# Mamba tower kernel: u*B of 12 states on TensorE in pairs of row tiles, five banks in the ring, last unit split by state

## The chip, the cores and the metric

The kernel runs on the 8 cores of one Trainium2 chip. Each core works alone on 4 of the 32 images (16 tokens each, so 64 token columns) with all the weights; nothing is exchanged between cores. The time is the device time of the slowest core in microseconds (us), and the median of the runs counts.

## The reference

Patches of 16x16 pixels become 16 tokens of width 192. Four Mamba layers follow, then a layer norm, a mixture of 8 experts with the top 2 used, and a last norm. The change touches the Mamba layers alone. One layer does, for 384 channels, 16 states, and rank 12 of dt:

```
xin, z = split(x @ inw.T)                    # 2 * 384
xc  = silu(causal_conv4(xin) + convb)
dt, Bs, Cs = split(xc @ xpw.T)               # 12, 16, 16
dt  = softplus(dt @ dtw.T + dtb)
dA  = exp(dt[..., None] * A)                 # channel x state, per token
dBu = (dt * xc)[..., None] * Bs[:, None, :]  # u = dt * xc, times B
h_t = dA_t * h_(t-1) + dBu_t                 # over the 16 tokens of an image
y   = sum over states of h_t * C_t + xc * Dp
out = (y * silu(z)) @ outw.T ; x = layernorm(out) * g + b + x
```

## The kernel before

On a core the 384 channels lie as 3 groups (C) of 128 partitions, and the 64 token columns (NTOK) of the 4 images stand side by side, so an array over channels and tokens is 128x192 (CT = 192). The 16 states are cut into 8 units of 2 states; an array of one unit is 128x384. Every engine has its own list of instructions, and the engines meet only through semaphores. For the scan stage of a layer the order on each engine is written out by hand in tuples at the top (lines 50 to 58), with one letter for a step and a number for the unit:

- ScalarE (ACT_ORDER): D = decay (lines 687 to 701), dA = exp(dt*A); for the units of DTA_ACT as six activations of one state and one channel group each, for the others as one activation over dt*A, which GpSimd has made. V = u_copy (line 703), the copy of the transposed u from PSUM. [...]
- GpSimd (POOL_ORDER): A = times_A (line 1060), dt*A. C = times_C (line 1068), h*C.
- VectorE (DVE_ORDER): B = times_B (line 843), u*B into a bank of PSUM. S = scan (line 854), the recurrence of one unit, reading dA and dBu. C = times_C (line 863), h*C.
- TensorE (PE_ORDER): P = outer (line 431), u*B by matmul: u is transposed (u_transposes, line 424) so that tokens are the contraction, and multiplied with Bd, for each state a diagonal matrix of B made by diag_B (line 1053). Y = y_sum (line 468): two matmuls by the identity for each unit, which add h*C of its two states into psY.

u*B of units 0 to 3 is made by VectorE and of units 4 to 7 by TensorE. A unit's u*B lies in one bank of PSUM. `ring` has three banks, psX2, psZ and the second bank of psB, taken in turn in the order of the scans (dBu, line 243); the fourth and later ones wait until the scan three before has read its bank. B and C of all states are spread over the partitions by B_rows and C_rows into psB and psC.

The scans run in the order 0, 1, 7, 4, 6, 2, 5, 3. VectorE does h*C of units 7 and 3, GpSimd that of the other six. After the last scan (unit 3) come its h*C, its part of the sum (Y, 3), then gate_y (line 873), the multiplication by silu(z), out_proj, and the norm (norm_stats, centre, norm_diag, norm_out).

An fp32 matmul stands in the profile as two TensorE records. keep_busy and add_zeros (lines 523 to 532) issue matmuls of zeros, whose counts stand in BUSY (line 82); "abs" are two of them ahead of softplus_sum, "uT" two behind y_skip. gain_rows (line 491) makes the norm's gain in psO between the first and second Y, and gain_copy (line 713) is ScalarE's last step of the stage. In the last layer residual_transposes (line 515) stands in place of gain_rows and writes to psO.

Of the kernel before, what the change touches and what calls it, by code (L numbers as in the profile page):

```python
# [16 lines left out]
LAYERS = 4  # L17
D = 192
DI = 384
NST = 16  # L20
# [3 lines left out]
B = 32  # L24
BC = B // CORES
NTOK = BC * T
C = DI // 128
# [22 lines left out]
DTA_ACT = (0, 3, 5)  # L50
ACT_ORDER = (("D", 0), ("D", 1), ("V", 0), ("K", 0), ("K", 1), ("D", 7), ("K", 5), ("D", 4), ("D", 2), ("K", 4),
             ("K", 2), ("K", 6), ("D", 6), ("D", 5), ("D", 3))
DVE_ORDER = (("B", 0), ("B", 1), ("S", 0), ("S", 1), ("S", 7), ("S", 4), ("C", 7), ("B", 2), ("S", 6), ("S", 2),
             ("S", 5), ("B", 3), ("S", 3), ("C", 3))
POOL_ORDER = (("A", 1), ("A", 4), ("A", 7), ("A", 2), ("C", 0), ("A", 6), ("C", 1), ("C", 4), ("C", 6), ("C", 2),
             ("C", 5))
PE_ORDER = (("P", 7), ("P", 4), ("P", 6), ("Y", 0), ("P", 5), ("Y", 7), ("Y", 1), ("Y", 4), ("Y", 6), ("Y", 2),
             ("Y", 5), ("Y", 3))
# [10 lines left out]
NB_PE = NST - NB_DVE  # L69
# [7 lines left out]
CONV_ORDER = ((0, 0), (1, 0), (2, 0), (1, 1), (3, 0), (2, 1), (1, 2), (3, 1), (2, 2), (3, 2))  # L77
CONV_DVE = units_of(CONV_ORDER, 0)
# [3 lines left out]
BUSY = dict(tok=12, tok_T=1, in_first=2, x_proj=0, abs=2, softplus=1, uT=2, norm=3, in_proj=1, hT=15, logits=4)  # L82
# [5 lines left out]
def tower_program(nc, patches, tok_w, tok_b, in_w, xp_w, dt_w, out_w, lngb, gtok, smalls, a_log,  # L88
# [8 lines left out]
    with ctx:  # L97
# [67 lines left out]
        BT = sb("BT", [NTOK, NB_PE])  # L165
# [57 lines left out]
        bT_out = psO[0:NTOK, 0:NB_PE]  # L223
        uT_out = psO[0:NTOK, 0:C * 128].rearrange("p (c n) -> p c n", c=C)
        ring = (psX2, psZ, psB[:, 1, :])
# [20 lines left out]
        def by_state(ap, i):  # L246
            return ap.rearrange("p (c n t) -> p c n t", c=C, n=NU[i])
# [8 lines left out]
        zeros_set, dtw_zero, low_set, rows_set, pads_set, misc_set, dA_zero = sem("zeros_set"), sem("dtw_zero"), sem("low_set"), sem("rows_set"), sem("pads_set"), sem("misc_set"), sem("dA_zero")  # L256
# [41 lines left out]
        with nc.Block() as block:  # L298
# [49 lines left out]
            def _(pe):  # L348
# [57 lines left out]
                def b_tokens(l):  # L406

                    for c in range(C):
                        mm = pe.matmul(bT_out, xc[:, c, 0:NTOK], xpw_sb[:, l, c, 2 * NST + NB_DVE:3 * NST],
                                       start=(c == 0), stop=(c == C - 1))  # L410
                    mm.then_inc(bT_mm, 1)
# [12 lines left out]
                def u_transposes(l):  # L424
                    pe.wait_ge(u_done, l + 1)
                    pe.wait_ge(BT_done, l + 1)
# [746 lines left out]
```

## Time and profile before

| | us |
|---|---|
| median of 3 runs (lowest, highest) | 134.06 (134.04, 134.14) |
| the profiled execution | 134.5 |
| its span, core 5, the slowest | 132.7 |
| spans of the other cores | 131.0 to 132.3 |
| busy: TensorE matmul, VectorE, ScalarE, GpSimd | 119.1, 83.4, 67.4, 55.9 |
| layers 0, 1, 2, 3: first dt instruction on VectorE starts at | 17.77, 41.09, 64.39, 87.69 |

The span is from the first to the last instruction of the slowest core; 1.8 us of the profiled execution lie around it. In the rows below PE is TensorE's matmuls, PEld its weight loads, DVE VectorE, ACT ScalarE, POOL GpSimd. L475 is line 475 of the kernel before. Times are microseconds, unless a row's column says ns.

### The profile page before, as it was taken

To read this page: it belongs to the slowest core of one execution; us is meant where nothing else is said; L and a number is where in the kernel's file an instruction comes from. 1 tells how busy PE (TensorE), PEld (TensorE's weight loads), DVE (VectorE), ACT (ScalarE), POOL (GpSimd) and SP (SyncE) were. 2 spreads that over 40 slices of the span, in tenths; PEclk is the share of its full clock that TensorE was granted. 3 is DMA by queue.
4 is the path that set the end of the run, shared out by engine and by line. 5 is a ranking of instruction groups with operands and counts; after the bars stand their busy time and mean duration, and the time that the engine had idled before them with its cause. 6 is when DMAs were issued, how large, how long until landed. Compare 5 with 4: busy or idle time off the path is not lost.

```text
span 132.7 us, 2564 instructions; the slowest of 8 cores (131.0 to 132.7 us)
## 1 busy us (share of the span) xinstructions
PE 119.1 (90%) x877; PEld 86.8 (65%) x877; DVE 83.4 (63%) x214; ACT 67.4 (51%) x199; POOL 55.9 (42%) x85
## 2 busy tenths in 40 slices
PE   6789988997999799799979979997999999999960
PEld 2249768884976788497678849767974434646840
DVE  6626379964737996463799746379974569816121
ACT  3005878913685891268589126859811165508101
POOL 7001589940158995015799502579950000000000
PEclk9999999999999999999999999999999999999997
DMA  2996997000049799999999999700000000000000
GB/s 77 226 200 97 257 258 186 10 0 0 5 135 216 185 207 214 303 294 249 276 279 276 272 273 278 208 27 0 0 0 0 0 5 0 0 0 0 5 0 15
DMA packets 8068, 16.70 MB, mean 126 GB/s; under 512 B 1948, under 2 KB 4440, under 8 KB 8056
## 3 DMA queue, kind: packets, MB, share of 16 engines
q1 hardware_dynamic: 7256, 16.22, 48.7%
q10 hardware_dynamic: 800, 0.32, 1.3%
q8 instruction: 7, 0.11, 0.3%
q14 instruction: 5, 0.04, 0.1%
HBM read 16.49 MB, written 0.05 MB: 125 GB/s over the span
## 4 chain that ended last, share of the span: by engine, by line
PE 76%; ACT 8%; DVE 6%; DMA 5%; issue 2%; SPq 0%; DVEq 0%
PE psY L475 18%; PE psY L617 6%; DMA tokw_sb<-in_tok_w_dram 5%; PE psX L442 5%; PE psY L526 4%; PE psZ L366 4%; PE psO L487 4%; ACT dA L694 3%; PE psC L366 3%; PE psB L442 3%; PE psX L402 3%; PE psC L597 2%; PE psB L597 2%; PE psZ L442 2%; PE psX L419 2%
## 5 line engine op out<-in xcount | busy, mean ns | idle before, releaser
L475 PE MATMUL psY<-hs,ident 128*128 128x192 f32 x128 | 24.2, 338 | 0.1
L1073 POOL TENSOR_TENSOR hs<-hs,Cb 128x384 f32<-128x384 f32 x24 | 23.3, 996 | 0.0
L475 PEld LDWEIGHTS psY<-hs,ident 128*128 128x128 f32 x128 | 20.3, 189 | 2.1 <-POOL hs L1073 0.8
L694 ACT ACTIVATE dA<-dt,na_sb 128x60 f32<-128x60 f32 x72 | 17.8, 330 | 4.9 <-DVE dt L840 4.9
L526 PE MATMUL psY<-zeros 128*128 128x512 bf16 x58 | 17.6, 417 | 1.0 <-DVE zeros L905 1.0
L1064 POOL TENSOR_TENSOR dtA<-dt,na_sb 128x384 f32<-128x384 f32 x20 | 16.6, 850 | 1.7 <-POOL BCs L1049 1.7
L860 DVE TENSOR_TENSOR_SCAN hs<-dA,psX 128x384 f32<-128x384 f32 x12 | 11.2, 937 | 0.5
L860 DVE TENSOR_TENSOR_SCAN hs<-dA,psZ 128x384 f32<-128x384 f32 x12 | 11.3, 943 | 0.4
L700 ACT ACTIVATE dA<-dtA 128x360 f32<-128x360 f32 x20 | 9.5, 496 | 2.6 <-POOL dtA L1064 2.3
L526 PEld LDWEIGHTS psY<-zeros 128*128 128x128 bf16 x58 | 5.7, 107 | 6.6 <-issue 3.0
L1082 POOL TENSOR_TENSOR xTb<-xT,lngb_sb 96x128 f32<-96x128 f32 x4 | 1.6, 395 | 17.2 <-DVE xT L903 17.2
L723 ACT ACTIVATE lnv<-mv,veps_col 64x1 f32<-64x1 f32 x3 | 0.9, 294 | 15.6 <-DVE mv L882 15.6
L617 PE MATMUL psY<-wo_sb,hs 128*64 128x192 f32 x96 | 8.5, 329 | 0.0
L860 DVE TENSOR_TENSOR_SCAN hs<-dA,psB 128x384 f32<-128x384 f32 x8 | 7.5, 941 | 0.1
L776 ACT ACTIVATE dA<-hb 128x384 f32<-128x384 f32 x8 | 4.1, 522 | 6.9 <-DVE hb L970 6.6
L617 PEld LDWEIGHTS psY<-wo_sb,hs 128*64 128x64 f32 x96 | 6.6, 137 | 1.3 <-issue 0.5
L731 ACT ACTIVATE lnv<-mv,eps_col 64x1 f32<-64x1 f32 x3 | 0.9, 294 | 12.1 <-DVE mv L882 12.1
L442 PE MATMUL psX<-Bd,uT 128*128 128x128 f32 x48 | 7.0, 281 | 0.0
L1090 POOL TENSOR_TENSOR xd<-xc,sm_sb 128x192 f32<-128x192 f32 x4 | 2.0, 511 | 11.2 <-ACT xc L667 11.2
L442 PEld LDWEIGHTS psX<-Bd,uT 128*128 128x128 f32 x48 | 6.0, 191 | 1.0 <-issue 1.0
L442 PE MATMUL psB<-Bd,uT 128*128 128x128 f32 x24 | 3.7, 291 | 3.3 <-ACT uT L705 2.4
L487 PE MATMUL psO<-outw_sb,yg 128*64 128x192 f32 x24 | 4.7, 331 | 1.5 <-DVE yg L877 1.5
(175 smaller groups left out, 231.7 us busy)
## 6 DMA issues: line engine op xcount, KB each, us to landing
wo_sb<-in_wo_dram SPq DMA_DIRECT2D x8, 576.0 KB, 15.4
wia_sb<-in_wi_dram SPq DMA_DIRECT2D x8, 288.0 KB, 14.3
inw_sb<-in_in_w_dram SPq DMA_DIRECT2D x3, 576.0 KB, 8.0
bi_sb<-in_bi_dram SPq DMA_DIRECT2D x2, 768.0 KB
wib_sb<-in_wi_dram SPq DMA_DIRECT2D x16, 96.0 KB, 13.8
outw_sb<-in_out_w_dram SPq DMA_DIRECT2D x4, 288.0 KB, 5.9
xpw_sb<-in_xp_w_dram SPq DMA_DIRECT2D x4, 192.0 KB
wia_sb<-in_wi_dram SPq DMA_DIRECT2D x8, 96.0 KB, 14.3
```

The lines of the kernel that those rows point to most:

```text
L366: return pe.matmul(dst, inw_sb[:, l % 2, k, e * 128:(e + 1) * 128], xT[:, l, k, :], start=(k == 0), stop=(k == 1))
L442: mm = pe.matmul(by_state(dBu(i), i)[:, c, :, :], uT[:, c, :], Bd[:, n0:n0 + NU[i], :], start=True, stop=True)
L475: mm = pe.matmul(y_in, ident[:, :], by_state(unit(hs, i), i)[:, :, n, :], start=False, stop=last, skip_group_check=True)
L487: mm = pe.matmul(psO[0:NTOK, 0:D], yg[:, c, :], outw_sb[:, l, c, :], start=(c == 0), stop=(c == C - 1))
L526: pe.matmul(bank[:, :], zeros[:, :], zeros[:, 0:1].to_broadcast([128, 512]), start=True, stop=True)
L597: mm = pe.matmul(up_bank[p % 2][half][o * NTOK:(o + 1) * NTOK, 0:HALF], hT[:, 0, 0:NTOK], wia_sb[:, 2 * p + o, half * HALF:(half + 1) * HA ...
L617: mm = pe.matmul(down[o * NTOK:(o + 1) * NTOK, :], hgT[:, p % 2, f, o * NTOK:(o + 1) * NTOK], wo_sb[:, 2 * p + o, f, :], start=(p == 0 and ...
L694: a = act.activation(seqs(by_state(unit(dA, i), i)[:, c, n, :])[:, :, 1:T], seqs(dt[:, c, :])[:, :, 1:T], ACT.Exp, scale=na_sb[:, l, c, U0 ...
L700: act.activation(seqs(unit(dA, i))[:, :, 1:T], seqs(unit(dtA, i))[:, :, 1:T], ACT.Exp).then_inc(dA_done, 1)
L860: dve.tensor_tensor_scan(unit(hs, i), unit(dA, i), dBu(i), 0.0, ALU.mult, ALU.add).then_inc(scan_done, 1)
L1064: pool.tensor_tensor(by_state(unit(dtA, i), i), dt[:, :, :].unsqueeze(2).to_broadcast([128, C, n, NTOK]), na_sb[:, l, :, n0:n0 + n].unsque ...
L1073: pool.tensor_tensor(by_state(unit(hs, i), i), by_state(unit(hs, i), i), Cb[:, m0:m0 + n, :].unsqueeze(1).to_broadcast([128, C, n, NTOK]), ...
```

## The change

Units 2 to 7 (12 states) get their u*B from TensorE, units 0 and 1 from VectorE. u is transposed by six matmuls in place of three transposes, so that uT holds it twice, in partitions 0 to 63 and 64 to 127; Bd and BT hold the first unit of each pair (2,3), (4,5), (6,7) in the upper half of the partitions and the second in the lower. outer_pair issues for each channel group one matmul from rows 0 to 63 and one from rows 64 to 127, into two banks. The ring has five banks, with psO and the first bank of psC added; a pair that uses psC waits until ScalarE has copied C of units 0 to 3. The C copies go in three groups in place of six units. The scans run in the order 0, 1, 3, 2, 5, 4, 6, 7. The last unit, 7 (SPLIT), lies state by state, is scanned in two instructions and multiplied by C in two, and each state's matmul of the sum waits for its own. VectorE does h*C of units 5, 6 and 7, GpSimd that of 0, 1, 3, 2, 4. gain_rows stands ahead of softplus_sum, in place of the two matmuls of zeros there (kept in the last layer), and gain_copy ahead of ScalarE's list. residual_transposes stands after out_proj and writes to psZ. BUSY["uT"] is 1.

```
 NU = (2,) * 8
 UNITS = len(NU)
 U0 = tuple(sum(NU[:i]) for i in range(UNITS))
-DTA_ACT = (0, 3, 5)
-ACT_ORDER = (("D", 0), ("D", 1), ("V", 0), ("K", 0), ("K", 1), ("D", 7), ("K", 5), ("D", 4), ("D", 2), ("K", 4),
-             ("K", 2), ("K", 6), ("D", 6), ("D", 5), ("D", 3))
-DVE_ORDER = (("B", 0), ("B", 1), ("S", 0), ("S", 1), ("S", 7), ("S", 4), ("C", 7), ("B", 2), ("S", 6), ("S", 2),
-             ("S", 5), ("B", 3), ("S", 3), ("C", 3))
-POOL_ORDER = (("A", 1), ("A", 4), ("A", 7), ("A", 2), ("C", 0), ("A", 6), ("C", 1), ("C", 4), ("C", 6), ("C", 2),
-             ("C", 5))
-PE_ORDER = (("P", 7), ("P", 4), ("P", 6), ("Y", 0), ("P", 5), ("Y", 7), ("Y", 1), ("Y", 4), ("Y", 6), ("Y", 2),
-             ("Y", 5), ("Y", 3))
+DTA_ACT = (0, 4, 7)
+PE_PAIRS = ((2, 3), (4, 5), (6, 7))
+CB_GROUPS = ((0, 1), (2, 3), (4,))
+ACT_ORDER = (("D", 0), ("V", 0), ("D", 1), ("D", 3), ("K", 0), ("K", 1), ("D", 2), ("D", 5), ("K", 2), ("D", 4),
+             ("D", 6), ("D", 7))
+DVE_ORDER = (("B", 0), ("B", 1), ("S", 0), ("S", 1), ("S", 3), ("S", 2), ("S", 5), ("C", 5), ("S", 4), ("S", 6),
+             ("C", 6), ("S", 7), ("C", 7))
+POOL_ORDER = (("A", 1), ("A", 3), ("A", 2), ("A", 5), ("C", 0), ("C", 1), ("A", 6), ("C", 3), ("C", 2), ("C", 4))
+PE_ORDER = (("P", 0), ("P", 1), ("P", 2), ("Y", 0), ("Y", 1), ("Y", 5), ("Y", 3), ("Y", 2), ("Y", 6), ("Y", 4),
+            ("Y", 7))
...
-NB_PE = NST - NB_DVE
+NB_PE = (NST - NB_DVE) // 2
...
+SPLIT = SCAN_ORDER[-1]
+SCANS = UNITS + NU[SPLIT] - 1
+YC_DVE = len(HC_DVE) + NU[SPLIT] - 1
...
-BUSY = dict(tok=12, tok_T=1, in_first=2, x_proj=0, abs=2, softplus=1, uT=2, norm=3, in_proj=1, hT=15, logits=4)
+BUSY = dict(tok=12, tok_T=1, in_first=2, x_proj=0, abs=2, softplus=1, uT=1, norm=3, in_proj=1, hT=15, logits=4)
...
-        bT_out = psO[0:NTOK, 0:NB_PE]
-        uT_out = psO[0:NTOK, 0:C * 128].rearrange("p (c n) -> p c n", c=C)
-        ring = (psX2, psZ, psB[:, 1, :])
+        bT_out = psO[0:NTOK, 0:2 * NB_PE]
+        uT_out = psO[:, 0:C * 128].rearrange("p (c n) -> p c n", c=C)
+        ring = (psX2, psZ, psB[:, 1, :], psO, psC[:, 0, :])
...
-            return ap.rearrange("p (c n t) -> p c n t", c=C, n=NU[i])
+            return ap.rearrange("p (n c t) -> p c n t" if i == SPLIT else "p (c n t) -> p c n t", c=C, n=NU[i])
...
                 def u_transposes(l):
                     pe.wait_ge(u_done, l + 1)
-                    pe.wait_ge(BT_done, l + 1)
+                    pe.wait_ge(BT_done, 2 * (l + 1))
+                    if l < LAYERS - 1:
+                        pe.wait_ge(gain_done, l + 1)
                     for c in range(C):
-                        mm = pe.transpose(uT_out[:, c, :], u[:, c, :], ident[:, :])
+                        for h in range(2):
+                            mm = pe.matmul(uT_out[h * NTOK:(h + 1) * NTOK, c, :], u[:, c, :], ident[:, :],
+                                           start=True, stop=True, skip_group_check=True)
                     mm.then_inc(uT_mm, 1)
...
-                def outer(l, i):
-
-                    q = SCAN_ORDER.index(i)
-                    if l == 0:
-                        pe.wait_ge(rows_set, 2)
+                def outer_pair(l, j):
+
                     pe.wait_ge(uT_done, l + 1)
                     pe.wait_ge(Bd_done, l + 1)
+                    q = max(SCAN_ORDER.index(i) for i in PE_PAIRS[j])
+                    if q >= RING - 1:
+
+                        pe.wait_ge(Cb_done, len(CB_GROUPS) * l + 2)
                     if q >= RING:
-                        pe.wait_ge(scan_done, UNITS * l + q - RING + 1)
-                    n0 = U0[i] - NB_DVE
+                        pe.wait_ge(scan_done, SCANS * l + q - RING + 1)
                     for c in range(C):
-                        mm = pe.matmul(by_state(dBu(i), i)[:, c, :, :], uT[:, c, :], Bd[:, n0:n0 + NU[i], :],
-                                       start=True, stop=True)
+                        for h, i in enumerate(PE_PAIRS[j]):
+                            rows = slice(h * NTOK, (h + 1) * NTOK)
+                            mm = pe.matmul(by_state(dBu(i), i)[:, c, :, :], uT[rows, c, :], Bd[rows, 2 * j:2 * j + 2, :],
+                                           start=True, stop=True, skip_group_check=True)
                     mm.then_inc(dBu_mm, 1)
...
                     for n in range(NU[i]):
+                        if i == SPLIT and n > 0:
+                            pe.wait_ge(hC_dve, YC_DVE * l + HC_DVE.index(i) + 1 + n)
...
-                    keep_busy(BUSY["abs"])
+                    if l < LAYERS - 1:
+                        gain_rows(l)
+                    if l == LAYERS - 1:
+                        keep_busy(BUSY["abs"])
...
+                        dict(P=outer_pair, Y=y_sum)[step](l, i)
                     out_proj(l)
+                    if l == LAYERS - 1:
+                        residual_transposes()
...
-                def C_copy(l, i):
-                    act.wait_ge(C_mm, NST // NB * l + banks_to(i))
-                    m0 = sum(NU[j] for j in HC_POOL if j < i)
-                    act.activation(Cb[:, m0:m0 + NU[i], :].rearrange("p n t -> p (n t)"),
-                                   C_all[:, state_cols(U0[i], NU[i])], ACT.Copy).then_inc(Cb_done, 1)
+                    act.activation(uT[:, :, :], uT_out, ACT.Copy).then_inc(uT_done, 1)
+
+                def C_copy(l, g):
+                    i, n = CB_GROUPS[g][0], sum(NU[j] for j in CB_GROUPS[g])
+                    act.wait_ge(C_mm, NST // NB * l + banks_to(CB_GROUPS[g][-1]))
+                    act.activation(Cb[:, U0[i]:U0[i] + n, :].rearrange("p n t -> p (n t)"),
+                                   C_all[:, state_cols(U0[i], n)], ACT.Copy).then_inc(Cb_done, 1)
 
...
-                    dve.tensor_copy(BT[:, :], bT_out).then_inc(BT_done, 1)
+                    for h in range(2):
+                        rows = slice(h * NTOK, (h + 1) * NTOK)
+                        dve.tensor_copy(BT[rows, :].rearrange("p (q n) -> p q n", n=2),
+                                        bT_out.rearrange("p (q h n) -> p q h n", h=2, n=2)[:, :, h, :]
+                                        ).then_inc(BT_done, 1)
...
+                        j = [i in pair for pair in PE_PAIRS].index(True)
+                        dve.wait_ge(dBu_mm, len(P_ORDER) * l + P_ORDER.index(j) + 1)
+                    if i != SPLIT:
+                        dve.tensor_tensor_scan(unit(hs, i), unit(dA, i), dBu(i), 0.0, ALU.mult,
+                                               ALU.add).then_inc(scan_done, 1)
+                        return
+                    for n in range(NU[i]):
+                        cols = slice(n * CT, (n + 1) * CT)
+                        dve.tensor_tensor_scan(unit(hs, i)[:, cols], unit(dA, i)[:, cols], dBu(i)[:, cols], 0.0, ALU.mult,
+                                               ALU.add).then_inc(scan_done, 1)
...
+                    dve.wait_ge(Cb_done, len(CB_GROUPS) * (l + 1))
+                    if i == SPLIT:
+                        for m in range(n):
+                            dve.wait_ge(scan_done, SCANS * l + SCAN_ORDER.index(i) + 1 + m)
+                            h = by_state(unit(hs, i), i)[:, :, m, :]
+                            dve.tensor_tensor(h, h, C_all[:, state_cols(n0 + m, 1)].unsqueeze(1).to_broadcast([128, C, NTOK]),
+                                              ALU.mult).then_inc(hC_dve, 1)
+                        return
...
-                    pool.wait_ge(BT_done, l + 1)
-                    pool.tensor_tensor(Bd[0:NTOK, :, :], ident[0:NTOK, 0:NTOK].unsqueeze(1).to_broadcast([NTOK, NB_PE, NTOK]),
-                                       BT[:, :].unsqueeze(2).to_broadcast([NTOK, NB_PE, NTOK]),
+                    pool.wait_ge(BT_done, 2 * (l + 1))
+                    if l == 0:
+                        pool.wait_ge(misc_set, MISC)
+                    pool.tensor_tensor(Bd[:, :, :], ident2[:, :].unsqueeze(1).to_broadcast([128, NB_PE, NTOK]),
+                                       BT[:, :].unsqueeze(2).to_broadcast([128, NB_PE, NTOK]),
                                        ALU.mult).then_inc(Bd_done, 1)
```

## Rows read from the trace of the kernel before

**Rows 1.** Page of the slowest core.

```profile
span 132.7 us, 2564 instructions; the slowest of 8 cores (131.0 to 132.7 us)
```

**Rows 2.** Chain that ended last, layer 2, in order of time: start, length, what.

```profile
62.45 0.43 PE psY L526 x2
...
64.78 1.52 ACT dA L694 x6
...
67.11 0.94 PE psB L442 x6
68.05 0.67 PE psX L442 x6
...
71.01 0.47 PE psO L497 x4
...
71.48 5.02 PE psY L475 x28
```

**Rows 3.** Timeline of VectorE, layer 2: start, length, then idle before in brackets.

```profile
62.48 0.23 DVE L831 COPY BCf<-psB 128x64 f32<-128x64 f32 x1 [0.93 <-PE psB L396]
...
64.78 0.36 DVE L936 TENSOR_TENSOR u<-dt,xc 128x192 f32<-128x192 f32 x1
...
66.33 0.95 DVE L860 TENSOR_TENSOR_SCAN hs<-dA,psX 128x384 f32<-128x384 f32 x1
67.20 0.93 DVE L860 TENSOR_TENSOR_SCAN hs<-dA,psZ 128x384 f32<-128x384 f32 x1
68.16 0.95 DVE L860 TENSOR_TENSOR_SCAN hs<-dA,psB 128x384 f32<-128x384 f32 x1
...
69.87 0.53 DVE L869 TENSOR_TENSOR hs<-hs,psC 128x384 f32<-128x384 f32 x1
70.32 0.56 DVE L850 TENSOR_TENSOR psB<-u,psB 128x384 f32<-128x384 f32 x1
...
73.98 0.95 DVE L860 TENSOR_TENSOR_SCAN hs<-dA,psZ 128x384 f32<-128x384 f32 x1
...
74.97 0.55 DVE L869 TENSOR_TENSOR hs<-hs,psC 128x384 f32<-128x384 f32 x1
...
76.53 0.49 DVE L877 TENSOR_TENSOR yg<-psY,sz 128x64 f32<-128x64 f32 x3 [1.01 <-PE psY L475]
```

**Rows 4.** Timeline of TensorE's weight loads, layer 2.

```profile
63.43 0.30 PEld L419 LDWEIGHTS psX<-lnw,ident 128*128 128x128 f32 x2 [0.42 <-ACT lnw L685]
...
75.57 0.62 PEld L475 LDWEIGHTS psY<-hs,ident 128*128 128x128 f32 x4 [0.17 <-DVE hs L869]
```

**Rows 5.** Timeline of ScalarE, layer 2.

```profile
66.20 0.49 ACT L700 ACTIVATE dA<-dtA 128x360 f32<-128x360 f32 x1
66.59 0.47 ACT L705 ACTIVATE uT<-psO 64x384 f32<-64x384 f32 x1
66.97 0.42 ACT L710 ACTIVATE Cb<-psC 128x128 f32<-128x128 f32 x2
...
70.38 2.92 ACT L694 ACTIVATE dA<-dt,na_sb 128x60 f32<-128x60 f32 x12
```

**Rows 6.** Timeline of GpSimd, layer 2.

```profile
64.88 3.32 POOL L1064 TENSOR_TENSOR dtA<-dt,na_sb 128x384 f32<-128x384 f32 x4 [0.42 <-POOL BCs L1049]
...
69.12 0.82 POOL L1064 TENSOR_TENSOR dtA<-dt,na_sb 128x384 f32<-128x384 f32 x1
...
69.91 4.82 POOL L1073 TENSOR_TENSOR hs<-hs,Cb 128x384 f32<-128x384 f32 x5
```

**Rows 7.** Timeline of TensorE, layer 2.

```profile
65.22 0.49 PE L428 MATMUL psO<-ident,u 128*64 128x128 f32 x3
```

**Rows 8.** Groups by line and shape: count, busy us, mean ns of one, idle before.

```profile
L617 PE MATMUL psY<-wo_sb,hs 128*64 128x192 f32 x96 | 8.5, 329 | 0.0
...
L592 PE MATMUL psB<-wib_sb,hT 64*64 64x384 f32 x16 | 1.8, 508 | 0.0
```

**Rows 9.** Instructions of L475: ns least, median, most; first and last start.

```profile
L475 PE MATMUL psY<-hs,ident x128: 326/326/430, 22.6 to 99.5; 128*128 128x192 f32 x128
```

## Prediction: what the change does to the time

> **What bounds the kernel now.** I read the page first: a span of 132.7 us in a profiled execution of 134.5, so 1.8 us lie around it [rows 1]. Then I read the chain of waits in order of time. The four layers repeat to within 0.1 us, 23.3 us apart, so layer 2 stands for all four. From its u at 64.78 to the first yg at 76.53 are 11.75 us; in the other three it is 11.77, 11.75 and 11.76 [rows 2, 3]. This stretch is all that the change can shorten by much.
>
> The chain shows TensorE in most of it: 5.02 us of y sums in 28 records [rows 2]. That is only half of the truth. The timeline of VectorE shows no gap at all from u to the end of the last h*C at 74.97 + 0.55 = 75.52, and TensorE's weight loads for the last unit had to wait for exactly that (75.57, 0.17 idle, released by VectorE) [rows 3, 4]. From there to yg it is 76.53 - 75.57 = 0.96 us, two states in four records. GpSimd's last h*C ends at 69.91 + 4.82 = 74.73 [rows 6], and its unit is summed just before. So three engines end within a microsecond: VectorE first, TensorE with 28 * 0.165 = 4.6 us of sums in 5.0 right behind it, GpSimd third. A change that relieves VectorE alone soon meets the other two.
>
> **Prices.** On VectorE, start to start: a scan 67.20 - 66.33 = 0.87; a scan followed by the h*C of the same unit 74.97 - 73.98 = 0.99; an operation of 128x384 elements followed by another unit's 70.32 - 69.87 = 0.45. An operation of 128x192 lasts 0.36 against 0.55, so 0.19 less: 0.26 start to start [rows 3]. No half scan is in the trace. Its bounds are half of 0.87, 0.44, and the half plus the 0.12 by which a dependent pair is longer (0.99 - 0.87), 0.56; I take 0.46, near the lower end, because the two halves don't depend on each other.
>
> On TensorE a record of 128 columns takes 0.67 / 6 = 0.112, and the first group of six 0.94, so 0.27 more for start and end [rows 2]. A record of the sum takes (0.93 - 0.43) / 3 = 0.165, 0.93 being the last four less the 0.03 to yg and 0.43 the longest record [rows 4, 9].
>
> Do pairs of tiles run at once? The down projection alternates two column tiles: 8.5 / 96 = 0.089 a record of 192 columns, against 24.2 us in 128 records, 0.19, for the untiled sum (0.165 in a stream). The up projection's remainder uses four tiles of 64x64, two row halves times two column halves, into two banks: 1.8 / 16 = 0.11 for 384 columns, which at 0.165 for 192 would cost 0.33 alone [rows 8]. So row tiles overlap too, in two banks and on the same output partitions, as here. A pair of units is then 12 records in 0.67 us, with start and end 0.94. The other bound is no overlap: 12 * 0.112 = 1.34, with start and end 1.61. I take the first, by the rows of this very form.
>
> The longest record of a sum, one that follows other shapes or a pause, lasts 430 ns against the usual 326 [rows 9]. [...]
>
> **The change, followed from u at 64.78.**
>
> Ahead of u: the second BT copy on VectorE (not in the trace; between 0.1 and 0.25 us for a copy this small, the BCf copy being 0.23) falls in 0.93 us of idle time before BCf [rows 3]. Bd is now 384 elements on 128 partitions in place of 512 on 64 and costs GpSimd no more. gain_rows, 0.47, takes the place of two matmuls of zeros, 0.43 [rows 2]; the next fixed point is the weight load at 63.43, which waited 0.42 for lnw [rows 4], so the 0.04 vanish. gain_copy fits between lnw and dt on ScalarE. Price of all that 0; if the cover were gone, 0.2 a layer.
>
> Transposes: 12 records in place of 3, from 65.22 [rows 7]. Overlapped as column pairs they take 0.67, at the down projection's 0.089 they take 1.06; I take 0.84 (0.07 each): ready at 65.22 + 0.77 + 0.27 = 66.26.
>
> ScalarE: D0 is done at 64.78 + 1.52 = 66.30 as before [rows 2]. The u copy, which stood behind D1, can start at 66.29 and ends at 66.76 (0.47); D1 starts 0.39 later and is done at 67.17; D3 at 67.6; then K0 and K1 (256 columns each, between 0.27 for 128 and 0.47 for 384, so some 0.37) until 68.15; D2 68.55; D5 68.95; K2; D4 (1.42) until 70.5 [rows 5].
>
> GpSimd: four A until 68.20, C0 until 69.15, C1 70.1, A6 70.9, C3 71.9, C2 72.8, C4 73.8, at 0.96 each and 0.82 for A [rows 6]. One operation less than before. D6 waits for A6: 71.4, and D7 (six activations) ends at 72.9.
>
> TensorE: P0 from 66.80, done 67.74; P1 waits for K1 and starts at 68.2, done 69.1; P2 waits for the third scan.
>
> VectorE: S0 66.33 (set by D0, as now), S1 67.20, S3 68.07, S2 68.94, S5 69.81, C5 70.80, S4 71.25, S6 72.12, C6 73.11, S7 73.56 and 74.02, C7 74.48 and 74.74, end 75.10. Each input is there at least 0.3 us before, save D1 (0.03); S7's D7 has 0.7. Removed are two B (0.45, and 0.57 for the last, on which the next scan depends) and the 0.1 that the scan at 68.16 waited for TensorE; added are one C with its dependence (0.99 - 0.87 + 0.45 = 0.57) and 0.12 for the dependence of another. VectorE ends 0.42 earlier.
>
> The end of the sum: Y6 can load from 73.11 + 0.55 + 0.04 = 73.70. Y4 (C4 at 73.8) and Y7 follow without a gap: 12 records, of which four are the known 0.96 and eight cost 8 * 0.165 = 1.32, so yg at 75.98. The last half of C7 alone would allow 75.14 + 0.96 - 0.33 = 75.77, less. So TensorE's queue from C6 on sets the end, and the split brings only 0.1: unsplit, C7 would end near 75.1 too and yg come at 76.1. The gain is 76.53 - 75.98 = 0.55 us a layer.
>
> Behind yg nothing gets shorter. In the last layer residual_transposes, two records, go ahead of fifteen matmuls of zeros; at most 0.1 is lost there.
>
> Sum: 4 * 0.55 = 2.2 us. The profiled execution of 134.5 would be 132.3; the median of 134.06 lies 0.4 under it, and less 2.2 is 131.86. I say 131.8.
>
> **Rivals.**
>
> Row tiles don't overlap, column tiles do. A pair costs 1.61. P0 ends at 68.4, S3 starts 0.35 later, and the sums, for which TensorE is free only at 70.9, run through: 32 records from 70.9 end at 70.9 + 31 * 0.165 + 0.33 = 76.34. Gain 0.17 a layer: 133.4. Against it stands the 0.11 of rows 8.
>
> The u copy comes late. V stands ahead of D1 and D3, so whatever delays the transposes delays the scans. If the twelve records don't overlap (12 * 0.112), V starts at 66.75, D1 is done at 67.6, S1 slips 0.45, and the end moves to 76.43: gain 0.1 a layer, 133.7. For it: the two tiles read the same moving rows, which no row shows. Against: the down projection's pairs.
>
> No pair overlaps and TensorE becomes the bound (the slower side). Transposes until 66.75, P0 from 67.27 and three pairs of 1.34 in a row until 71.4, then 32 records of sums: 71.4 + 0.1 + 31 * 0.165 + 0.33 = 76.95, yg 0.4 later than now, 1.7 us in all: 135.7. It decides once P and Y together leave TensorE no gap before the last C, that is from some 0.8 us of extra work on. What speaks for it is that TensorE already sums for 5.0 of the last 5.1 us.
>
> The sum isn't TensorE's but VectorE's: if the steps of the sums are shorter than read, the end is the last half of C7, 75.77: gain 0.76, 131.0.
>
> **How the numbers follow.** Forecast (131.0 to 132.6) 0.60; row tiles serial 0.08; late u copy 0.10; no overlap, slower, 0.06; VectorE's end 0.05; and 0.11 for orders of the four engines that fit less well than my schedule, 0.07 of it with no change and 0.04 slower. The range 130.8 to 133.6 holds the forecast, VectorE's end, serial row tiles and part of the late copy. What a measurement of this kernel can tell from no change is 0.2%, 0.27 us. Faster: 0.60 + 0.08 + 0.10 + 0.05 = 0.83; the same 0.07; slower 0.06 + 0.04 = 0.10.
>
> **What would show it.** In the timeline after: outer products of 12 records in about 0.95 us (1.6: row tiles serial); the u copy at 66.3, relative to u 1.5 us; scans 0.87 apart from S0 to S5 without a wait; from Y6 to the last sum no gap on TensorE; yg 11.2 us after u, in place of 11.75. If VectorE shows waits for dA before S1, S6 or S7, my ScalarE schedule is wrong; if GpSimd's C4 ends after 74.3, its load is. A granted clock under 0.99 in a layer would spoil all of it.

## Result and the profile after

The changed kernel takes 132.66 us (median, 132.58 to 133.03) against 134.1 us of the kernel before in the same comparison: ratio 0.9886, 95% interval 0.9868 to 0.9904. It is faster by 1.4 to 1.5 us; 2.2 had been forecast. The profiled execution took 133.03 us against 134.5. One run of the kernel before in this comparison (137.1 us) and one of `best` below (137.31 us) were slow ones, some per cent longer than the rest; they count in the medians and not in the ratios.

VectorE in layer 2 of the changed kernel (timeline of core 7, columns as in [rows 3]; L863 is times_B, L875 and L880 scan, L892 and L896 times_C, L904 gate_y):

```profile
span 131.3 us, 2661 instructions; the slowest of 8 cores (129.8 to 131.3 us)
```

```profile
64.27 0.36 DVE L963 TENSOR_TENSOR u<-dt,xc 128x192 f32<-128x192 f32 x1
...
65.83 0.95 DVE L875 TENSOR_TENSOR_SCAN hs<-dA,psX 128x384 f32<-128x384 f32 x1
66.70 0.93 DVE L875 TENSOR_TENSOR_SCAN hs<-dA,psZ 128x384 f32<-128x384 f32 x1
67.55 0.93 DVE L875 TENSOR_TENSOR_SCAN hs<-dA,psB 128x384 f32<-128x384 f32 x1
68.39 0.93 DVE L875 TENSOR_TENSOR_SCAN hs<-dA,psO 128x384 f32<-128x384 f32 x1
69.24 0.93 DVE L875 TENSOR_TENSOR_SCAN hs<-dA,psC 128x384 f32<-128x384 f32 x1
70.30 0.55 DVE L896 TENSOR_TENSOR hs<-hs,psC 128x384 f32<-128x384 f32 x1
70.77 0.95 DVE L875 TENSOR_TENSOR_SCAN hs<-dA,psX 128x384 f32<-128x384 f32 x1
71.63 0.93 DVE L875 TENSOR_TENSOR_SCAN hs<-dA,psZ 128x384 f32<-128x384 f32 x1
72.69 0.55 DVE L896 TENSOR_TENSOR hs<-hs,psC 128x384 f32<-128x384 f32 x1
73.16 0.99 DVE L880 TENSOR_TENSOR_SCAN hs<-dA,psB 128x192 f32<-128x192 f32 x2
74.07 0.59 DVE L892 TENSOR_TENSOR hs<-hs,psC 128x192 f32<-128x192 f32 x2
75.56 0.49 DVE L904 TENSOR_TENSOR yg<-psY,sz 128x64 f32<-128x64 f32 x3 [0.89 <-PE psY L487]
```

Seven scans and two multiplies follow one another without a wait. The yg comes 75.56 - 64.27 = 11.29 us after u, where it took 11.75 before [rows 3]. The same difference, layer by layer: 11.70, 11.29, 11.29, 11.29 after; 11.77, 11.75, 11.75, 11.76 before. All eight cores agree to 0.02. From yg to the next u little moved: 11.57, 11.51, 11.50 after, 11.55 before. So nearly the whole gain is in this stretch, 1.46 us of it: 0.46 in each of three layers, and only 0.07 in the first. (The 0.05 in the second and third gap comes back under the order of the waits.)

TensorE, the first pair of row tiles (L452; the first two and the last two of its 12 records):

```profile
66.23 0.37 PE L452 MATMUL psO<-Bd,uT 64*128 64x128 f32 x1
66.23 0.37 PE L452 MATMUL psB<-Bd,uT 64*128 64x128 f32 x1
...
66.89 0.27 PE L452 MATMUL psO<-Bd,uT 64*128 64x128 f32 x1
66.89 0.27 PE L452 MATMUL psB<-Bd,uT 64*128 64x128 f32 x1
```

The two tiles run side by side: 66.89 + 0.27 - 66.23 = 0.93 us for the pair, 0.94 forecast.

The weight loads of TensorE in the same stretch (L452 are the outer products, L487 the sums), against [rows 4]:

```profile
69.14 0.19 PEld L452 LDWEIGHTS psZ<-Bd,uT 64*128 64x128 f32 x1
69.18 0.19 PEld L452 LDWEIGHTS psB<-Bd,uT 64*128 64x128 f32 x1
69.49 2.69 PEld L487 LDWEIGHTS psY<-hs,ident 128*128 128x128 f32 x16
72.36 0.62 PEld L487 LDWEIGHTS psY<-hs,ident 128*128 128x128 f32 x4 [0.18 <-POOL hs L1102]
73.30 1.92 PEld L487 LDWEIGHTS psY<-hs,ident 128*128 128x128 f32 x12 [0.32 <-DVE hs L896]
```

The last twelve records start when C6, the h*C of unit 6, is done (0.32 idle, released by VectorE) and run through: 75.56 - 73.30 = 2.26 us to yg, as the prediction had it (2.28). So TensorE's queue from C6 on sets the end, and C6 starts 0.09 later than forecast: 72.69 - 64.27 = 8.42 us after u against 8.33. What makes C6 late is in the two places where a multiply follows its own scan: 70.30 - 69.24 = 1.06 and 72.69 - 71.63 = 1.06, priced at 0.99.

The first layer has one line that the others don't have (VectorE, changed kernel, core 7):

```profile
25.57 0.93 DVE L875 TENSOR_TENSOR_SCAN hs<-dA,psZ 128x384 f32<-128x384 f32 x1
27.04 0.56 DVE L896 TENSOR_TENSOR hs<-hs,psC 128x384 f32<-128x384 f32 x1 [0.54 <-DVE hs L875]
```

Here C6 starts 1.47 us after its scan, 0.41 more than in the other layers. The releaser named is that scan, which had ended 0.54 earlier. The chain of waits calls most of it issue, which is time in which the engine waited for nothing that the profile shows:

```profile
24.71 1.80 DVE hs L875 x2
26.59 0.45 issue
27.04 0.57 DVE hs L896
```

Two questions follow. Why does the pair cost 1.06 us, and what holds C6 in the first layer?

### The profile page after: what moved, and what is told of

Its sections match the earlier page's. It is cut to its first block, busy times and chain, and to the rows that moved or that the text cites. A ratio compares the mean times of both kernels' runs of the same rounds, so it can differ in the third digit from the quotient of the medians.

```text
span 131.3 us, 2661 instructions; the slowest of 8 cores (129.8 to 131.3 us)
## 1 busy us (share of the span) xinstructions
PE 118.4 (90%) x935; PEld 85.4 (65%) x935; DVE 82.2 (63%) x222; ACT 66.0 (50%) x187; POOL 50.3 (38%) x79
## 4 chain that ended last, share of the span: by engine, by line
PE 69%; DVE 10%; ACT 7%; issue 5%; DMA 5%; SPq 0%; DVEq 0%
PE psY L487 15%; PE psY L626 6%; DVE hs L875 6%; PE psY L535 6%; DMA tokw_sb<-in_tok_w_dram 5%; ACT dA L703 5%; PE psZ L371 4%; PE psO L497 4%; PE psC L371 3%; PE psX L407 3%; PE psC L606 2%; PE psB L606 2%; PE psB L394 2%; PE psX L452 2%; PE psZ L452 2%
## 5 line engine op out<-in xcount | busy, mean ns | idle before, releaser
L487 PE MATMUL psY<-hs,ident 128*128 128x192 f32 x128 | 24.0, 339 | 0.5 <-DVE hs L896 0.4
L487 PEld LDWEIGHTS psY<-hs,ident 128*128 128x128 f32 x128 | 20.4, 189 | 3.5 <-DVE hs L896 1.7
L703 ACT ACTIVATE dA<-dt,na_sb 128x60 f32<-128x60 f32 x72 | 18.3, 337 | 4.3 <-DVE dt L853 4.3
L1102 POOL TENSOR_TENSOR hs<-hs,Cb 128x384 f32<-128x384 f32 x20 | 19.5, 999 | 0.0
L535 PE MATMUL psY<-zeros 128*128 128x512 bf16 x52 | 15.8, 423 | 1.0 <-DVE zeros L932 1.0
L535 PEld LDWEIGHTS psY<-zeros 128*128 128x128 bf16 x52 | 5.2, 108 | 6.4 <-issue 2.8
L875 DVE TENSOR_TENSOR_SCAN hs<-dA,psX 128x384 f32<-128x384 f32 x8 | 7.6, 950 | 0.6
L452 PE MATMUL psB<-Bd,uT 64*128 64x128 f32 x48 | 7.5, 289 | 0.0
L875 DVE TENSOR_TENSOR_SCAN hs<-dA,psZ 128x384 f32<-128x384 f32 x8 | 7.4, 928 | 0.0
L371 PE MATMUL psZ<-xT,inw_sb 96*128 96x128 f32 x48 | 6.0, 275 | 0.0
L452 PEld LDWEIGHTS psB<-Bd,uT 64*128 64x128 f32 x48 | 5.9, 187 | 0.0
L452 PE MATMUL psX<-Bd,uT 64*128 64x128 f32 x24 | 3.6, 284 | 2.3 <-DVE hs L875 2.3
```

What stands on the lines that cost most here:

```text
L371: return pe.matmul(dst, inw_sb[:, l % 2, k, e * 128:(e + 1) * 128], xT[:, l, k, :], start=(k == 0), stop=(k == 1))
L452: mm = pe.matmul(by_state(dBu(i), i)[:, c, :, :], uT[rows, c, :], Bd[rows, 2 * j:2 * j + 2, :], start=True, stop=True, skip_group_check=True)
L487: mm = pe.matmul(y_in, ident[:, :], by_state(unit(hs, i), i)[:, :, n, :], start=False, stop=last, skip_group_check=True)
L535: pe.matmul(bank[:, :], zeros[:, :], zeros[:, 0:1].to_broadcast([128, 512]), start=True, stop=True)
L703: a = act.activation(seqs(by_state(unit(dA, i), i)[:, c, n, :])[:, :, 1:T], seqs(dt[:, c, :])[:, :, 1:T], ACT.Exp, scale=na_sb[:, l, c, U0 ...
L875: dve.tensor_tensor_scan(unit(hs, i), unit(dA, i), dBu(i), 0.0, ALU.mult, ALU.add).then_inc(scan_done, 1)
```

## Experiments

All are the changed kernel with the edit shown, but for before_wait_last, which is the kernel before with an edit. Times are medians. The kernel before took 134.45 us beside shift10, shift6, wait_first and unsplit, 134.16 beside best, states8, unsplit_wait and rows_serial, and 134.46 beside states8_busy and before_wait_last. The changed kernel itself was run beside none of these, and medians of different sets differ by some tenths for no reason of the kernel (the kernel before alone gave 134.06 to 134.46). What settles tenths below is the trace, in which u to yg repeats to 0.02 us on all eight cores wherever the clock stays up.

**Late record in the first layer.** The late multiply is the 60th record in VectorE's list of instructions on all eight cores (with semaphore records counted). Either its place in the list holds it (theory A), or something that happens at that time or in that unit does. Ten tiny memsets in the prologue, ahead of the first layer, move each later record ten places down the list.

```
+        spare = sb("spare", [128, 16])
...
+                for j in range(10):
+                    dve.memset(spare[:, j:j + 1], 0.0)
```

> The changed kernel with ten tiny memsets more on VectorE in the prologue, where it waits 3.5 us for the tokens anyway. Theory A, a place in VectorE's instruction list: the 0.41 us that h*C of unit 6 lost in layer 0 belong to the 60th record of VectorE's list, so the loss moves ten records back, onto a scan (S2) that VectorE's sequencer reaches 0.8 us before it can start, and is hidden. u to yg in layer 0 is 11.28 as in the other layers (11.69 now), and the median is 0.4 under the changed kernel's: 132.25. Theory B, something of layer 0 itself (its DMA traffic, a PSUM bank, a first use): h*C of unit 6 still starts 0.41 late, u to yg is 11.69, median 132.65.

Measured: 132.05 us (131.9 to 132.17), ratio 0.9821 (0.978 to 0.9861). VectorE, first layer:

```profile
24.88 0.93 DVE L876 TENSOR_TENSOR_SCAN hs<-dA,psZ 128x384 f32<-128x384 f32 x1
25.95 0.56 DVE L897 TENSOR_TENSOR hs<-hs,psC 128x384 f32<-128x384 f32 x1
```

The multiply is on time (1.07), and u to yg is 11.28, 11.28, 11.29, 11.29. Ten more instructions made the kernel faster: the trace shows 0.41 us at this place, and the medians differ by 0.6 (over two sets). With six memsets the record at the 60th place is another one, the multiply of unit 5:

> The same with six memsets. Theory A: the 60th record is now h*C of unit 5 in layer 0, which follows its scan without slack; it starts 0.4 us late (1.47 after the start of its scan, in place of 1.06), h*C of unit 6 is on time 1.06 after its own scan, and u to yg in layer 0 is again 11.69. Theory B: unit 5 on time, unit 6 late by 0.41 as now.

Measured: 132.49 us in one run. VectorE, first layer:

```profile
22.62 0.93 DVE L876 TENSOR_TENSOR_SCAN hs<-dA,psC 128x384 f32<-128x384 f32 x1
24.09 0.56 DVE L897 TENSOR_TENSOR hs<-hs,psC 128x384 f32<-128x384 f32 x1 [0.54 <-DVE hs L876]
...
25.43 0.93 DVE L876 TENSOR_TENSOR_SCAN hs<-dA,psZ 128x384 f32<-128x384 f32 x1
26.49 0.55 DVE L897 TENSOR_TENSOR hs<-hs,psC 128x384 f32<-128x384 f32 x1
```

The 0.41 us moved to unit 5 (1.47), and unit 6 is on time (1.06). The place in the list decides, and neither the unit nor the time does. A third list agrees: in states8_busy below the 60th record is the scan of unit 4, and on core 5 it starts 0.51 us after the multiply ahead of it in the first layer and 0.47 in the second. What happens at the 60th place wasn't settled. A DMA transfer in flight it is not: on core 7 of the changed kernel no packet of any queue moved from 26.2 to 27.0 us, while the record was held.

**Order of the waits.** The kernel before writes the wait for the scan first in times_C (L865), and the changed one writes it last, behind C_mm and Cb_done, which are long satisfied. (This move is not among the lines of the diff above.) The trace of the changed kernel has a semaphore record between the scan and the multiply, with two semaphores in it, those of the scan and of Cb_done; the multiply itself names only that of C_mm, the wait written first. The record starts once the scan is over: in layer 2 (core 7) the scan of unit 5 ends at 70.16 us, the record lasts from 70.20 to 70.25, and the multiply starts at 70.30. The source view has the record once for each of the eight multiplies of units 5 and 6:

```profile
L895 DVEq EVENT_SEMAPHORE  x8: 50/50/50, 24.1 to 95.4; - x8
```

The experiment writes the scan's wait first again:

```
-                    dve.wait_ge(C_mm, NST // NB * l + banks_to(i))
-                    dve.wait_ge(Cb_done, len(CB_GROUPS) * (l + 1))
+                    if i != SPLIT:
+                        dve.wait_ge(scan_done, SCANS * l + SCAN_ORDER.index(i) + 1)
+                        dve.wait_ge(C_mm, NST // NB * l + banks_to(i))
+                        dve.wait_ge(Cb_done, len(CB_GROUPS) * (l + 1))
```

(for the split unit in the same way, ahead of its first half)

> The changed kernel with the wait for the scan written ahead of the waits for C_mm and Cb_done in times_C, as the kernel before had it. Theory C: only the first wait written is carried by the instruction itself, the others cost a semaphore instruction of their own, and where the last to come true is such a one the pair scan to h*C takes 1.06 in place of 0.99. Then the pairs of units 5 and 6 take 0.99 in every layer, the last unit's first h*C starts as before (it has no wait to serve), h*C of unit 6 starts 0.14 earlier after u, and u to yg is 11.15 in layers 1 to 3; 0.5 us less in all, 132.1. Rival: the 1.06 comes from the PSUM banks or from the unit's place, and nothing moves: 132.65.

Measured: 131.48 us (131.25 to 131.84), ratio 0.9777 (0.9732 to 0.9822); u to yg 11.09, 11.08, 11.09, 11.09. VectorE, layer 2:

```profile
68.16 0.93 DVE L875 TENSOR_TENSOR_SCAN hs<-dA,psC 128x384 f32<-128x384 f32 x1
69.13 0.56 DVE L899 TENSOR_TENSOR hs<-hs,psC 128x384 f32<-128x384 f32 x1
...
70.46 0.93 DVE L875 TENSOR_TENSOR_SCAN hs<-dA,psZ 128x384 f32<-128x384 f32 x1
71.42 0.55 DVE L899 TENSOR_TENSOR hs<-hs,psC 128x384 f32<-128x384 f32 x1
```

A pair is 0.97 and 0.96 in place of 1.06, twice ahead of C6, and the end follows by 0.20 a layer. The multiply now names the scan's semaphore, and the record with the two others (L888) stands at 67.76 us, 1.37 ahead of the multiply at 69.13 and 0.40 ahead of its scan. Counted from the end of the scan, the multiply starts 0.04 later where the scan's wait is first (69.13 - 68.16 - 0.93) and 0.13 later where it is last (70.30 - 69.24 - 0.93); the 0.99 of [rows 3] is the same 0.04 behind a scan of 0.95. The first layer lost its late record as well: the 60th record is still this multiply, but the semaphore record ahead of it is now passed at 24.68 us, 0.56 before the scan starts, and the multiply starts 0.03 after the scan's end. So whatever delays the 60th would have room to happen behind the running scan. That last step is argued from the 0.45 above and not shown.

The same should show in the kernel before, turned round. There one pair of a scan and its own multiply follows directly in each layer [rows 3]:

```
-                    dve.wait_ge(scan_done, UNITS * l + SCAN_ORDER.index(i) + 1)
                     dve.wait_ge(C_mm, NST // NB * l + banks_to(i))
 
                     dve.wait_ge(Cb_done, len(HC_POOL) * (l + 1))
+                    dve.wait_ge(scan_done, UNITS * l + SCAN_ORDER.index(i) + 1)
```

> The kernel before with one edit that the change also makes: at VectorE's h*C multiplies the wait for the scan stands last instead of first. Theory: the wait written last costs 0.07 to 0.1 us wherever the multiply follows its own scan; before has one such pair a layer, so the last pair takes 1.06 in place of 0.99 us, u to yg 11.83 to 11.86 in place of 11.75 us, the median 0.3 to 0.4 us above before (134.4 to 134.5). In the first layer a late record may show as well (0.4 us more there). Rival: the order is worth nothing here, u to yg stays at 11.75 us.

Measured: 135.32 us (134.44 to 135.84), ratio 1.0068 (1.0043 to 1.0093); u to yg 11.87, 11.85, 11.86, 11.86. VectorE, layer 2:

```profile
73.64 0.95 DVE L860 TENSOR_TENSOR_SCAN hs<-dA,psZ 128x384 f32<-128x384 f32 x1
74.72 0.55 DVE L869 TENSOR_TENSOR hs<-hs,psC 128x384 f32<-128x384 f32 x1
```

1.08 against 0.99 [rows 3], and 0.10 more a layer on every core. The trace accounts for 0.4 us, while the median moved by 0.9 with a wide spread (the traced run is the fastest of five); the other 0.5 stays unexplained. No late record showed in the first layer: in this kernel the 60th record is a scan behind another scan.

The change holds a second case that nobody planned. The kernel before waits for the gain ahead of out_proj in layers 0 to 2 (L484, L486), so there the wait for yg is a semaphore record of its own (0.05 us long), and the weight load behind it names only the gain's semaphore; the changed kernel takes the wait for the gain away, and only layer 0 has another one first, for the weights. The source views count three such records before and one after:

```profile
L486 PEldq EVENT_SEMAPHORE  x3: 51/51/51, 30.2 to 76.8; - x3
```

```profile
L496 PEldq EVENT_SEMAPHORE  x1: 51/51/51, 30.2 to 30.2; - x1
```

With the record out_proj's first matmul starts 0.37 us after yg (layer 2 before), without it 0.27 or 0.28 (layer 2 after; layer 3 in both kernels). That is the 0.05 by which the gaps behind yg of the second and third layer got shorter.

**The split.** The last unit whole again:

```
-SPLIT = SCAN_ORDER[-1]
-SCANS = UNITS + NU[SPLIT] - 1
-YC_DVE = len(HC_DVE) + NU[SPLIT] - 1
+SPLIT = None
+SCANS = UNITS
+YC_DVE = len(HC_DVE)
```

> The changed kernel with the last unit scanned, multiplied and summed as one, as the others are. By the forecast's schedule the split brings only 0.1 us a layer, as TensorE's queue from h*C of unit 6 on sets the end: u to yg 11.4 in layers 1 to 3, 133.1 in all. Rival: the last unit sets the end and the split is worth a whole state's scan, product and sum (0.46 + 0.2 + 0.33 = about 1.0 us a layer): 136.6. Second rival: nothing, 132.65.

Measured: 133.94 us (133.34 to 134.33), ratio 0.995 (0.9927 to 0.9973); u to yg 11.94, 11.53, 11.53, 11.54. VectorE, and then TensorE's weight loads, layer 2:

```profile
73.68 0.95 DVE L875 TENSOR_TENSOR_SCAN hs<-dA,psB 128x384 f32<-128x384 f32 x1
74.76 0.55 DVE L896 TENSOR_TENSOR hs<-hs,psC 128x384 f32<-128x384 f32 x1
```

```profile
75.36 0.62 PEld L487 LDWEIGHTS psY<-hs,ident 128*128 128x128 f32 x4 [0.28 <-DVE hs L896]
```

The last multiply is a dependent one again (1.08), and TensorE waits 0.28 for it: the last unit sets the end, as it did before the change. The split is worth 0.24 us a layer. The same with the scan's wait first (the edits of unsplit and wait_first together):

> wait_first with the last unit whole again. With the pairs of scan and h*C at 0.96 us the last multiply ends about 0.3 us sooner than in unsplit. Theory: the split is worth less here, u to yg 11.2 to 11.3 us against 11.09 with the split, median about 131.9 to 132.3 us. Rival: the split is worth the same 0.24 us a layer as between unsplit and the changed kernel; then u to yg is 11.33 us and the median 132.5 us.

Measured: 131.84 us (131.74 to 132.01), ratio 0.9806 (0.9767 to 0.9845); u to yg 11.23 in every layer, 0.14 above the split kernel with that order. So of the split's 0.24, 0.10 only made up for the badly placed wait, and 0.14 remain, close to the 0.12 between the forecast's 76.1 and 75.98.

**Do the row tiles overlap because they alternate?** The loops of the outer product are swapped, so that six records on rows 0 to 63 come first, and then six on rows 64 to 127.

```
-                    for c in range(C):
-                        for h, i in enumerate(PE_PAIRS[j]):
+                    for h, i in enumerate(PE_PAIRS[j]):
+                        for c in range(C):
```

> The changed kernel with the 12 records of an outer product issued row tile after row tile (six on rows 0 to 63, then six on rows 64 to 127) in place of alternating. Theory: only records that stand next to each other in the queue overlap, so a pair of units takes about 1.6 us in place of 0.93; the first pair makes VectorE's scan of it wait and the sums behind run later; u to yg grows by 0.1 to 0.35 us a layer, median 133.1 to 133.9 us. Rival: the overlap is kept in this order too, a pair still takes about 0.93 us, and the median stays at 132.7 us.

Measured: 132.71 us (132.66 to 133.14), ratio 0.9884 (0.9843 to 0.9924); u to yg 11.76, 11.36, 11.35, 11.35. TensorE, layer 2 (the first pair; psO is the first row tile, psB the second):

```profile
65.73 0.60 PE L452 MATMUL psO<-Bd,uT 64*128 64x128 f32 x3
66.06 0.37 PE L452 MATMUL psB<-Bd,uT 64*128 64x128 f32 x1
66.17 0.27 PE L452 MATMUL psO<-Bd,uT 64*128 64x128 f32 x1
...
66.50 0.49 PE L452 MATMUL psB<-Bd,uT 64*128 64x128 f32 x3
```

Neither expectation: the second tile's records begin when the first tile has started three, and run beside the rest. The pair takes 66.99 - 65.73 = 1.26 us, between 0.93 and 1.61. On VectorE the scan that needs it waits 0.04, and the end comes 0.06 to 0.07 later. The alternation saves 0.33 us of TensorE here and 0.06 to 0.07 a layer of the kernel, by the trace; the medians (132.71 and 132.66, in two sets) don't show it.

**How much is the relief of VectorE worth?** Units 2 and 3 are multiplied on VectorE again, eight states stay on TensorE.

```
-PE_PAIRS = ((2, 3), (4, 5), (6, 7))
+PE_PAIRS = ((4, 5), (6, 7))
-DVE_ORDER = (("B", 0), ("B", 1), ("S", 0), ("S", 1), ("S", 3), ("S", 2), ("S", 5), ...
+DVE_ORDER = (("B", 0), ("B", 1), ("S", 0), ("S", 1), ("B", 3), ("S", 3), ("B", 2), ("S", 2), ("S", 5), ...
```

(PE_ORDER loses its third pair, and the multiply into psO also waits until ScalarE has copied uT out of it.)

> The changed kernel with only 8 of the 16 states' u*B on TensorE: units 2 and 3 are multiplied on VectorE again (two more multiplies of 16 x 128 columns a side there), units 4 to 7 stay on TensorE's row tiles. Theory: what sets yg is VectorE's run of scans and multiplies, so two units' multiplies come back onto it at about 0.5 us each; u to yg goes from 11.29 to about 12.2 to 12.3 us, and the median from 132.7 to about 136.5 us, slower than the kernel before. Rival: the outer products' place in TensorE's queue or the other engines set it; then u to yg moves by less than 0.3 us a layer and the median stays at or below 133.8 us.

Measured: 139.49 us (138.47 to 140.11), ratio 1.0366 (1.0311 to 1.0422). That is more than the theory's 136.5, and the granted clock is a part of it. Layer 2 of core 4, in stretches of 2 us (busy time of each engine, then PEclk):

```profile
68.00:70.00 2.00, 0.54 (x5) 0.20 (x5) 2.00 (x3) 2.00 (x7) 2.00 (x4) 1.00 1.02 322
70.00:72.00 2.00, 1.46 (x18) 1.29 (x20) 1.79 (x4) 1.94 (x8) 2.00 (x3) 0.71 1.07 258
72.00:74.00 2.00, 2.00 (x13) 1.78 (x12) 1.87 (x3) 1.52 (x6) 2.00 (x3) 0.50 1.04 329
...
76.00:78.00 2.00, 2.00 (x9) 2.00 (x8) 1.92 (x5) 0.00 (x0) 0.17 (x1) 0.58 1.02 303
78.00:80.00 2.00, 2.00 (x14) 2.00 (x13) 0.05 (x1) 0.00 (x0) 0.00 (x0) 1.00 1.09 257
```

TensorE idled 1.47 us ahead of its first pair, whose records still last 0.27 us each, and 0.54 ahead of the second, whose records last 0.42: the granted clock had fallen to 0.50. The 32 records of the sum took 7.80 us, and yg came 14.43 us after u; in layers where the clock stayed at 1.00 it was 12.62. The idle time alone doesn't decide: in layer 2 of core 2, idle for 1.50 and 0.51 us, the clock stayed at 1.00. To part the two, the gap is filled with matmuls of zeros:

```
                 def outer_pair(l, j):
+                    add_zeros((10, 3)[j])
```

> states8, where TensorE idled 1.47 us ahead of its first outer product and its granted clock then fell to half speed in many layers, with 10 matmuls of zeros ahead of that product and 3 ahead of the second. Theory: u to yg of states8 was 12.62 us where the clock stayed up and 13.0 to 14.4 where it fell, so with the gap filled it is 12.6 to 12.7 in every layer, the granted clock is above 0.98, and the median falls from 139.5 to 138.0 us; what is left, 1.33 us a layer over the changed kernel, is VectorE's two more multiplies. Rival: the clock falls all the same, or was not what stretched those layers; then 139.5 us.

Measured: 137.97 us (137.74 to 138.18), ratio 1.026 (1.0232 to 1.0289), granted clock 0.996 to 1.000, u to yg 12.68, 12.62, 12.62, 12.62, on all cores to 0.01. So about 1.5 us of states8 were the clock's, and 12.62 - 11.29 = 1.33 a layer is what the two multiplies cost VectorE: 0.66 each. Each stands directly ahead of the scan that needs it, so it costs 0.64 to 0.66 and not the 0.45 of an independent one; the theory had the direction and the slower verdict, and took the wrong price.

**The same cure in two more places.** This is wait_first with two more waits moved, at VectorE's step behind the last layer's rstd and, on the chain, TensorE's matmul behind the diagonal of rstd, in norm_out:

```
+                    pe.wait_ge(rdiag_done, l + 1)
                     pe.wait_ge(cent_done, l + 1)
-                    pe.wait_ge(rdiag_done, l + 1)
```

> The changed kernel with its scan's wait written first at the h*C multiplies (as in wait_first), and beside it two waits reordered outside the scan stage: in norm_out TensorE's wait for the diagonal of rstd before its wait for the centred tile, so that the late one is carried by the matmul, and the rstd wait first before the x copies. If the order of waits is worth what the 0.14 us of issue between the diagonal and the matmul suggests, u to yg stays at 11.09 us in every layer, yg to the next u falls from 11.50 to about 11.43, and the median is about 131.3 us. The rival: what the chain shows as issue there isn't the wait's order; then 131.5 us, as wait_first.

Measured: 131.34 us, ratio 0.9774 (0.9733 to 0.9814). In the chain of waits the issue time ahead of that matmul, 0.14 in the changed kernel, is now:

```profile
76.51 0.45 ACT rdiag L734
76.96 0.04 issue
77.00 0.38 PE psZ L522 x2
```

The matmul starts 0.10 earlier and itself lasts 0.03 longer (0.38 against 0.35). yg to the next u fell from 11.56, 11.50, 11.49 in wait_first to 11.48, 11.43, 11.42: 0.07 at each of three places, 0.2 in all. The medians (131.34 against 131.48) can't tell the two kernels apart; the trace can.

## Where the prediction held and where it failed

*The mechanism held in the stretch from u to yg.* Its end is set by TensorE's queue from C6 on, VectorE runs dense, and the gain comes from VectorE. ScalarE's schedule was within 0.15: the u copy at u + 1.43 (1.51 forecast), the C copies K0 and K1 (L719, from psC to Cb) done at u + 3.22 (3.37), D7 done at u + 8.07 (8.12); GpSimd's last C ended at u + 8.99 (9.02). The transposes took 0.88 from the first start to the last end, where 0.77 + 0.27 = 1.04 had been allowed. No wait for dA shows ahead of S1, S6 or S7. The first pair of row tiles took 0.93 (0.94), as the remainder of the up projection [rows 8] had suggested, so the three rivals that needed serial tiles fell together. The fourth, VectorE's own end, fell by the 0.32 that the load of Y6 waited for C6, with twelve records behind it. "Behind yg nothing gets shorter" missed 0.05 in each of two layers, by the wait that left out_proj. In the rival with serial row tiles 76.53 - 76.34 is 0.19 and not 0.17, which changes nothing.

*The terms that were mis-sized:*

- The dependent pair, "0.99". It is 1.06 with the waits in the changed order, and there are two of them ahead of C6, so 0.14 later; the other steps gave 0.05 back (the independent scans at 0.85 in place of 0.87, less 0.47 behind C5 in place of 0.45), which leaves the measured 0.09 a layer, 0.36 in four. I read the edit of times_C as one that adds waits that are long satisfied, and priced it at nothing. Restored, it gave 0.20 a layer, more than I missed, because 0.96 is below the 0.99 as well: a scan behind another scan lasts 0.93, and the one that I took the price from 0.95.
- The first layer, "repeat to within 0.1 us". True of the kernel before, not of the changed one: 0.41 more there, by the 60th record. No row of the kernel before shows it. Together 0.36 + 0.41 = 0.77 us, against the missed 2.2 - 1.46 = 0.74 in the trace. What makes the 60th record late stays open.
- The split, "0.1". It is worth 0.24. I let the unsplit C7 end near u + 10.3; it ends at 75.31, u + 10.52, and TensorE waits for it. The halves were priced rightly: two half scans and the first half multiply start within 74.07 - 73.16 = 0.91, 0.92 forecast. The error is in the unsplit alternative, not in the split, and it is mostly the same wait again: unsplit, the last pair is a third one of this kind (1.08 in place of 0.99), behind a C6 that is late already. It does not enter the sum of 2.2.
- The step from the row tiles to the sums. The rival in which no pair overlaps adds 0.1 between the two, and no run shows that term; the forecast's own sum has none. What the runs show there is the step from the last weight load of the outer products to the first of the sums: 69.49 - 69.18 = 0.31, in all four layers, where the steps of either kind are at most 0.165 while nothing is waited for, so it is longer by about 0.15 to 0.2. In the kernel before, with weight loads of 128 x 128 on both sides, the step at this place is 0.18 to 0.20. It costs nothing here, for TensorE waits for C4 and C6 later (0.18 and 0.32). What the engine does in it the trace doesn't show.

The range, 130.8 to 133.6, held the time, and faster came true; the narrower forecast of 131.0 to 132.6, given 0.60, missed it by 0.06. That the range held is its width: no rival named either of the two losses, and the orders that might "fit less well" had a chance and no price. The predicted 131.8 is about what the kernel reaches with its waits in another order (131.48), not what it did.

## What to carry to other kernels

Put the wait that comes last in time first in the code, at every instruction on the chain: 0.1 us each here, and 1.2 us in the whole kernel, by the trace and by the medians of 132.66 and 131.48 (the late record's 0.4 included). When a diff reorders waits or adds satisfied ones ahead of a late one, price it by the pair that it touches. And compare the same step in all layers of the trace: one that is late only once may be late by its place in the list of instructions and not by its work, and moving it by a few places tests that in one run.

## What the runs showed of the hardware

- At VectorE's multiplies by C the record of the multiply names the semaphore of the wait written first, and the two other waits stand in one semaphore record of 0.05 us ahead of it (multiply and record: C_mm, then scan and Cb_done, in the changed kernel and in before_wait_last; scan, then C_mm and Cb_done, in the kernel before and in wait_first). A late wait in such a record costs 0.09 to 0.10 us on VectorE (0.96 in wait_first to 1.06 in the changed kernel, 0.99 in the kernel before to 1.08 in before_wait_last) and 0.10 on TensorE (issue of 0.14 in the changed kernel to 0.04 in best; out_proj 0.37 to 0.27 us behind yg). With the scan's wait in the multiply the record ahead is passed while an earlier instruction runs (67.76 us, for a multiply at 69.13); with the scan's wait in the record it is passed only behind the scan (70.20, for a scan that ends at 70.16). Why the one order is dearer the runs don't show.
- The 60th record of VectorE's list was 0.41 us late on all cores where it was a multiply with the record of its scan's wait straight ahead of it (1.47 in place of 1.06, changed kernel). Moved by 6 places, the loss went to the record that then stood 60th (1.47 at unit 5, shift6); moved by 10, a scan with slack stood there and nothing was lost (u to yg 11.28, shift10). The page of the profile counts five packets in a queue of kind "instruction" (q14). One of them moved between 25.5 and 26.2 us, one between 27 and 30, and none while the record was held; whether they have to do with it wasn't tested.
- Two row tiles of 64 x 128 overlap nearly fully when their records alternate (12 in 0.93 us, changed kernel), and still by half when they don't (1.26, rows_serial, where no overlap would be 1.61, an estimate from [rows 2]). The second tile's records then start ahead of the first tile's last three (66.06 against 66.17), though they stand behind them in the list.
- In states8 TensorE's granted clock fell to 0.50 after 1.47 and 0.54 us of idle time with one pair between them (core 4, layer 2), and stayed at 1.00 after 1.50 and 0.51 (core 2, layer 2); the mean over a core was 0.941 to 0.996. With thirteen matmuls of zeros a layer it was 0.996 to 1.000, and the median 1.5 us less (139.49 to 137.97).
